# The last two attention units get banks of their own, a VectorE copy and one store queue

## The edit

The transposed weights of the last unit but one go to banks 0 and 1 of `ps_score`, those of the last unit to banks 2 and 3; the outputs of the last unit but one go to banks 0 and 1 of `ps_score` as well. VectorE copies the former's transposed weights in one instruction, where ScalarE had done it in two. The mode product of group 2 is made within the last loop step in the unused halves of `ps_pair`, and that of group 3 after the last outputs. The four stores of the last pair are all issued by ScalarE, where ScalarE and SyncE had issued two each.

```diff
@@ -310,8 +310,11 @@
         ps_u, ps_q = ps_pair[:, 0], ps_pair[:, 1]
         low_products = [ps_out[:, 0, 0:PART], ps_out[:, 0, PART:2 * PART]]
 
-        ps_turned = lambda u: ps_out if u < STEPS - 1 else ps_score
+        ps_turned = lambda u: ps_out if u < STEPS - 2 else ps_score[:, 0:2] if u == STEPS - 2 else ps_score[:, 2:4]
+
+        ps_heads = lambda u: ps_score[:, 0:2] if u == STEPS - 2 else ps_out
         ps_mode = lambda g: ps_score[:, 2 + g % 2]
+        ps_spare = ps_pair[:, :, 2 * PART:4 * PART]
         ps_spectral = lambda g: ps_out[:, g] if g < HEAD_GROUPS else (ps_q, ps_u)[g % 2]
 
         ps_image = [*(ps_score[:, s] for s in range(CHUNK)), ps_out[:, 0]]
@@ -387,6 +390,7 @@
         s_exp = sem("s_exp")
         s_pt = sem("s_pt")
         s_ptc = sem("s_ptc")
+        s_dveturn = sem("s_dveturn")
         s_u = sem("s_u")
         s_uc = sem("s_uc")
         s_out = sem("s_out")
@@ -407,7 +411,7 @@
         s_last = sem("s_last")
         s_lohi = sem("s_lohi")
         s_lodiff = sem("s_lodiff")
-        s_laststore = [sem(f"s_laststore{half}") for half in range(2)]
+        s_laststore = sem("s_laststore")
         s_conv = sem("s_conv")
         s_convc = [sem(f"s_convc{u}") for u in range(2)]
         s_image = sem("s_image")
@@ -426,13 +430,13 @@
                 return x_in[:, pair % LOADS]
             return mixed_fine[:, band, PAIR * j:PAIR * (j + 1)] if seg.length == HALF else mixed_coarse[:, band]
 
-        def store_last(queue, parts):
+        def store_last(queue):
 
             _, band, j = place_of(PAIRS - 1)
             queue.wait_ge(s_outc, STEPS)
-            for part in parts:
+            for part in range(4):
                 dst = fine_out[band][j][CHUNK * part:CHUNK * (part + 1)].rearrange("s q c -> q s c")
-                queue.dma_start(dst, lines(last_ring[QUARTER * part:QUARTER * (part + 1), :])).then_inc(s_laststore[parts[0] // 2], 16)
+                queue.dma_start(dst, lines(last_ring[QUARTER * part:QUARTER * (part + 1), :])).then_inc(s_laststore, 16)
 
         def wait_source(engine, pair):
 
@@ -551,8 +555,7 @@
                     return
                 n, m = places[band]
                 if p == PAIRS - 1:
-                    for half in range(2):
-                        sp.wait_ge(s_laststore[half], 32)
+                    sp.wait_ge(s_laststore, 64)
                 else:
                     sp.wait_ge(s_store[p % 2], stored(p))
                 row = HALF * n + 16 * j
@@ -578,9 +581,7 @@
                     store_columns(u)
                     continue
                 p = pair_with(u)
-                if p == PAIRS - 1:
-                    store_last(sp, (2, 3))
-                else:
+                if p < PAIRS - 1:
                     store_pair(p)
                 if p == last_coarse:
                     load_coarse_attention()
@@ -814,7 +815,9 @@
             def scale_heads(u):
 
                 dve.wait_ge(s_out, u + 1)
-                outs = ps_out[:, :, 0:2 * HEAD_OUT].rearrange("p b (g a) -> p b g a", a=AUG)
+                if u >= STEPS - 2:
+                    dve.wait_ge(s_scaled, u)
+                outs = ps_heads(u)[:, :, 0:2 * HEAD_OUT].rearrange("p b (g a) -> p b g a", a=AUG)
                 by_bank = recip.rearrange("p (b g) -> p b g", b=2)
                 nc.vector.reciprocal(by_bank, outs[:, :, :, CH]).then_inc(s_recip, 1)
                 dve.wait_ge(s_recip, u + 1)
@@ -947,6 +950,10 @@
             for n in range(-4, STEPS):
                 unit_step(n)
 
+            dve.wait_ge(s_u, STEPS - 3)
+            dve.wait_ge(s_pt, STEPS - 1)
+            turned = prob_t[:, (STEPS - 2) % 2].rearrange("p (k upper q) -> p upper k q", upper=2, q=HALF)
+            nc.vector.tensor_copy(turned, ps_turned(STEPS - 2).rearrange("p upper (k q) -> p upper k q", q=HALF)).then_inc(s_dveturn, 1)
             scale_heads(STEPS - 3)
             dve.wait_ge(s_fload[0], 16 * 4)
             add_attention(0).then_inc(s_fres, 1)
@@ -1060,6 +1067,9 @@
                 act.wait_ge(s_mdft, g + 1)
                 if g >= 2:
                     act.wait_ge(s_spec, g - 1)
+                if g == HEAD_GROUPS:
+                    copy(mode_dft[:, g % 2].rearrange("p (b c) i -> p b (c i)", b=2), ps_spare).then_inc(s_mdftc, 1)
+                    return
                 copy(mode_dft[:, g % 2].rearrange("p c i -> p (c i)"), ps_mode(g)).then_inc(s_mdftc, 1)
 
             def copy_tokens(p):
@@ -1139,6 +1149,8 @@
                     copy_spectral(SPECTRAL_COPY_STEPS[n])
                 if pair_at(n, SCALE) is not None:
                     deviations(pair_at(n, SCALE))
+                if n == STEPS - 1:
+                    copy_mode_dft(HEAD_GROUPS)
                 if segment_of(n):
                     exponentials(n)
                 if n in FIRST_WEIGHT_STEPS:
@@ -1179,15 +1191,12 @@
                     copy_mode_dft(MODE_COPY_STEPS[n])
 
             copy_attended(STEPS - 3)
-            copy_transposed(STEPS - 2)
             copy_transposed(STEPS - 1)
             copy_attended(STEPS - 2)
-            copy_mode_dft(HEAD_GROUPS)
+            copy_attended(STEPS - 1)
             copy_mode_dft(HEAD_GROUPS + 1)
-            copy_attended(STEPS - 1)
-            copy_mode_dft(HEAD_GROUPS + 2)
-            store_last(act, (0, 1))
-            for g in range(HEAD_GROUPS + 3, GROUPS):
+            store_last(act)
+            for g in range(HEAD_GROUPS + 2, GROUPS):
                 copy_mode_dft(g)
 
 
@@ -1226,7 +1235,10 @@
                 if g >= 2:
                     pe.wait_ge(s_mdftc, g - 1)
                 for c in range(4):
-                    last = mm(ps_mode(g)[:, PART * c:PART * (c + 1)], mode_w[:, 4 * g + c], dft, start=True, stop=True)
+                    of = ps_mode(g)[:, PART * c:PART * (c + 1)]
+                    if g == HEAD_GROUPS:
+                        of = ps_spare[:, c // 2, PART * (c % 2):PART * (c % 2 + 1)]
+                    last = mm(of, mode_w[:, 4 * g + c], dft, start=True, stop=True)
                 last.then_inc(s_mdft, 1)
 
             def spectral_product(g):
@@ -1305,7 +1317,7 @@
                 pe.wait_ge(s_exp, u + 1)
                 if u == 0:
                     pe.wait_ge(s_firstspec, HEAD_GROUPS)
-                elif u == STEPS - 1:
+                elif u >= STEPS - 2:
                     pe.wait_ge(s_sub, STEPS)
                 elif u >= 2:
                     pe.wait_ge(s_scaled, u - 1)
@@ -1321,7 +1333,12 @@
 
                 g, p = segment_of(u), pair_with(u)
                 pe.wait_ge(s_values, p + 1)
-                pe.wait_ge(s_ptc, 2 * u + 2)
+                if u == STEPS - 3:
+                    pe.wait_ge(s_mdftc, HEAD_GROUPS + 1)
+                if u == STEPS - 2:
+                    pe.wait_ge(s_dveturn, 1)
+                else:
+                    pe.wait_ge(s_ptc, 2 * min(u + 1, STEPS - 1))
                 if u >= 1:
                     pe.wait_ge(s_uc, u)
 
@@ -1347,8 +1364,10 @@
                 g = segment_of(u)
                 pe.wait_ge(s_uc, u + 1)
 
-                if u >= 1:
-                    pe.wait_ge(s_scaled, u)
+                if u == STEPS - 2:
+                    pe.wait_ge(s_dveturn, 1)
+                elif u >= 1:
+                    pe.wait_ge(s_scaled, min(u, STEPS - 2))
                 else:
                     pe.wait_ge(s_wfirst, UNITS)
                 if u == SEGMENTS[4].first:
@@ -1356,9 +1375,9 @@
                 if u == SEGMENTS[5].first:
                     pe.wait_ge(s_wlate, 2 * UNITS)
                 for head in range(HEADS):
-                    if head % 2 == 0:
-                        pe.wait_ge(s_ptc, 2 * min(u + 1, STEPS - 2) + 1 + head // 2)
-                    last = mm(ps_out[:, head // 2, HEAD_OUT * (head % 2):HEAD_OUT * (head % 2 + 1)], u_t[:, u % 2, PART * head:PART * (head + 1)],
+                    if head % 2 == 0 and u + 1 <= STEPS - 3:
+                        pe.wait_ge(s_ptc, 2 * (u + 1) + 1 + head // 2)
+                    last = mm(ps_heads(u)[:, head // 2, HEAD_OUT * (head % 2):HEAD_OUT * (head % 2 + 1)], u_t[:, u % 2, PART * head:PART * (head + 1)],
                               w_out[:, g.weights, head], start=True, stop=True)
                 last.then_inc(s_out, 1)
 
@@ -1367,6 +1386,9 @@
                     scores(n)
                 if segment_of(n - 2):
                     transposed_weights(n - 2)
+                if n == STEPS - 1:
+                    pe.wait_ge(s_uc, STEPS - 3)
+                    mode_dft_product(HEAD_GROUPS)
                 if segment_of(n + 1):
                     queries(n + 1)
                 if pair_at(n, TOKENS) is not None:
@@ -1394,21 +1416,18 @@
 
             transposed_weights(STEPS - 2)
             transposed_weights(STEPS - 1)
-            mode_dft_product(HEAD_GROUPS)
             outputs(STEPS - 3)
             attended(STEPS - 2)
-            mode_dft_product(HEAD_GROUPS + 1)
+            attended(STEPS - 1)
```

(11 more changed lines are left out.)

## The computation

```python
# x: (4, 128, 128, 32) f32
cur, hps = x, []
for _ in range(2):                        # two Haar levels
    w = _dwt2(cur); hps.append(w[..., C:]); cur = w[..., :C]
cur = cur + 0.25 * _axial_mhsa(cur, lp_p)
for l in (1, 0):
    # mix the 3 high bands of this level by mix_ws[l], attention on each
    att = _axial_mhsa(batched, hp_p)
    cur = _idwt2(concatenate([cur, hps[l] + 0.25 * 0.6 ** (1 - l) * att]))

def _axial_mhsa(x, p):                    # 4 heads of 32; along axis 1, then axis 2
    for axis in (1, 2):
        X = _layernorm(x, g, b)
        Q, K, V = X @ wq + bq, X @ wk + bk, X @ wv + bv
        x = (softmax(Q K^T / sqrt(32)) V) @ wp + bp
    return x

# then, along the first image axis:
trend = moving_average(x, 25)
xs = rfft(x - trend)[:64 modes]
y = trend + irfft(einsum('bmnc,cmk->bknc', xs, w_real + 1j * w_imag))
```

## Where the time went without the edit

| | |
|---|---|
| time, median of 3 runs (lowest, highest) | 288.07 us (287.55, 288.66) |
| profiled execution, its own time | 285.87 us |
| span of its slowest core (core 5) | 284.1 us |
| PE, matmul busy | 253.1 us, 89% |
| DVE busy | 223.8 us, 79% |
| ACT busy | 189.1 us, 67% |
| POOL busy | 146.1 us, 51% |
| chain that ended last, by engine | PE 54%, DVE 28%, ACT 7%, issue 5%, DMA 3% |
| L800, DVE, 128x1024 | 1091 ns each |

### Its profile

One profiled execution on the slowest core, in us unless ns is written; L12 is line 12 of the kernel. 1 busy time (PEld: TensorE's weight loads), 2 busy tenths in 40 slices (PEclk: granted clock), 3 DMA queues, 4 the chain that ended last, 5 costly groups with the idle time before them and its releaser, 6 DMA issues.

```text
span 284.1 us, 11411 instructions; the slowest of 8 cores (281.3 to 284.1 us)
## 1 busy us (share of the span) xinstructions
PE 253.1 (89%) x4680; PEld 220.3 (78%) x4680; DVE 223.8 (79%) x356; ACT 189.1 (67%) x378; POOL 146.1 (51%) x230
## 2 busy tenths in 40 slices
PE   0799769898998998999999999999999999978973
PEld 0688758787777787898988887789988888867972
DVE  1895978999995996686677879877777899994672
ACT  1943597778766777766767777866677877766221
POOL 5372543855542655486444637665747575614131
PEclk9999999999997999999999999999999999999999
DMA  7980000351110110101011131212122211122203
GB/s 140 216 145 2 0 5 2 72 109 21 16 15 12 17 16 13 23 12 21 12 23 38 33 58 39 49 37 56 39 51 75 49 33 25 35 60 39 49 30 139
DMA packets 36960, 12.96 MB, mean 46 GB/s; under 512 B 32075, under 2 KB 34635, under 8 KB 36908
## 3 DMA queue, kind: packets, MB, share of 16 engines
q1 hardware_dynamic: 36620, 12.19, 21.6%
q10 hardware_dynamic: 288, 0.03, 0.1%
HBM read 6.71 MB, written 4.19 MB: 38 GB/s over the span
## 4 chain that ended last, share of the span: by engine, by line
PE 54%; DVE 28%; ACT 7%; issue 5%; DMA 3%; SPq 1%; POOL 0%; ACTq 0%; POOLq 0%
PE ps_pair L1272 13%; PE ps_out L1361 11%; PE ps_score L1298 9%; DVE row_max L796 8%; PE ps_pair L1342 7%; DVE prob L800 6%; PE ps_out L1316 4%; DVE by_head L824 4%; ACT prob L1085 2%; PE ps_score L1229 2%; PE ps_pair L1256 2%; DMA narrow_in<-in_narrow 2%; ACT u_t L985 2%; PE ps_score L1424 2%; DVE x_var L812 1%
## 5 line engine op out<-in xcount | busy, mean ns | idle before, releaser
L796 DVE TENSOR_REDUCE row_max<-ps_score 128x16 f32<-128x1024 f32 (+1 forms) x48 | 52.1, 1085 | 17.7 <-PE ps_score L1298 17.5
L1272 PE MATMUL ps_pair<-z_t,w_score 128*128 128x128 f32 x384 | 57.0, 293 | 7.5 <-ACT u_t L985 6.5
L1298 PEld LDWEIGHTS ps_score<-z_t,q_t 32*128 32x128 f32 (+1 forms) x1664 | 47.0, 177 | 17.5 <-issue 15.4
L985 ACT ACTIVATE prob_t<-ps_out 128x512 f32<-128x512 f32 (+2 forms) x64 | 44.0, 714 | 24.2 <-PE ps_out L1316 24.0
L1272 PEld LDWEIGHTS ps_pair<-z_t,w_score 128*128 128x128 f32 x384 | 48.2, 197 | 11.7 <-issue 9.4
L1298 PE MATMUL ps_score<-z_t,q_t 32*128 32x64 f32 (+2 forms) x1664 | 53.1, 267 | 3.2 <-DVE prob L800 3.1
L1361 PE MATMUL ps_out<-w_out,u_t 128*128 128x132 f32 x384 | 52.7, 281 | 1.6 <-ACT prob_t L985 0.8
L800 DVE TENSOR_TENSOR prob<-ps_score,row_max 128x1024 f32<-128x1024 f32 (+1 forms) x48 | 52.4, 1091 | 1.7
L1361 PEld LDWEIGHTS ps_out<-w_out,u_t 128*128 128x128 f32 x384 | 47.4, 192 | 3.9 <-issue 2.7
L1085 ACT ACTIVATE prob<-prob 128x1024 f32<-128x1024 f32 (+1 forms) x48 | 45.1, 940 | 4.5 <-DVE prob L800 4.3
L679 POOL TENSOR_TENSOR head_pairs<-by_head 128x256 f32<-128x256 f32 x47 | 38.1, 811 | 12.2 <-DVE by_head L824 12.1
(11 more groups left out here) (110 smaller groups left out, 295.0 us busy)
## 6 DMA issues: line engine op xcount, KB each, us to landing
x_rows<-in_x SPq DMA_DIRECT2D x8, 256.0 KB, 6.7
fine<-out_ring SPq DMA_DIRECT2D x48, 32.0 KB, 2.0
x_in<-fine SPq DMA_DIRECT2D x24, 64.0 KB, 2.4
out<-row_diffs SPq DMA_DIRECT2D x4, 256.0 KB, 3.1
x_rows<-fine_out SPq DMA_DIRECT2D x12, 64.0 KB, 2.4
fine_out<-out_ring SPq DMA_DIRECT2D x44, 16.0 KB, 1.6
coarse_rows<-low SPq DMA_DIRECT2D x4, 128.0 KB, 3.3
x_rows<-high SPq DMA_DIRECT2D x2, 256.0 KB, 4.6
```

The costliest lines, as they stand in the source:

```text
L796: nc.vector.tensor_reduce(most, src, AX.X, ALU.max).then_inc(s_max, 1)
L985: copy = lambda out, src, scale=1.0: nc.scalar.activation(out, src, ACT.Copy, scale=scale)
L1272: last = mm(out, w_score[:, g.weights, head], tokens, start=True, stop=True)
L1298: last = mm(ps_score[rows, s, to:to + g.length], q_t[chans, u % 2, asking], z_t[chans, p % 2, keys], start=True, stop=True)
```

## On the chip

The kernel now needs 1.1% less time.

The changed kernel takes 285.0 us (median of 6 runs, lowest 283.72) where the kernel before takes 288.1 us. The ratio is 0.9891, 95% interval 0.9861 to 0.9922, which is 2.2 to 4.0 us less. One of the six executions took 297.59 us, with the cores of one die at a granted clock of 0.87 to 0.88, and is left out of the ratio. The profiled execution took 284.51 us.

What follows compares the result with a forecast made beforehand. The prediction took TensorE, then one store-and-load chain, to set the end in the last 30 us. The first image product's 2.2 us, less some 0.1 for trend additions, gave 286.0 us from 288.1, range 284.9 to 287.3.

Steps and rivals of the forecast that it cites:

- The last output product 2.2 us earlier: TensorE's tail: with two mode products moved from ahead of it, the last output product starts near 260.8 instead of 263.00.
- The last ring 2.1 us earlier: Last unit's output in SBUF: ready about 2.1 us before its earlier end at 265.98, following the last output product.
- VectorE's copy as a condition: Last two units: separate banks and VectorE's copy, about 1.1 us, let both transposed copies run side by side, attended products following closely.
- The rows landing 2.7 us earlier: Last store and load: four ScalarE issues end at 266.1, then store 1.56 and load 2.03 us; rows near 269.7, not 272.42.
- SyncE reaching the last two stores 2.2 us late: Kernel before: SyncE reached the last two stores only at 268.19, 2.2 us after the ring was ready.
- The spectral products ending 1.3 us earlier: TensorE's spectral stage: starts 2.2 us earlier, holds one more mode product of 0.9 us, ends about 271.85 instead of 273.15.
- the way to a slower kernel: Four issues hold ScalarE's mode copies, spectral products stall, VectorE's extra copy delays head scaling: about 289.6 us; slower: chance 0.05.
- The first image product 2.2 us earlier, and the end with it: First image product starts near 271.9 instead of 274.05, TensorE the later input; the 2.2 us reach the end nearly whole.
- the 2.1 us predicted: Whole kernel: 2.2 us from the earlier first image product, some 0.1 us lost to interleaved trend additions, giving 286.0 us.

## Afterwards

### Why the prediction was right, and where it wasn't

**The outcome and its cause.** Predicted were 286.0 us, 284.9 to 287.3, faster; measured were 285.0 us, ratio 0.9891 (0.9861 to 0.9922), near the lower edge of the range. The main cause is that the last attention units finish earlier without pushing the spectral products back. Counted on each core from VectorE's last subtraction of the row maximum (the mark below), the last ring (the last unit's output, from which its stores are made) comes at 10.45 us instead of 12.09, and the last output copy (VectorE's last instruction, ahead of the last output store) at 24.63 instead of 26.66 on average. The end of the span comes at 27.95 instead of 30.86: 2.03 of the 2.91 us are gained up to the last output copy, by the change, and 0.89 behind it, which nothing in the prediction is about. Two parts were tried alone. With only the two mode products put behind the outputs, the ring came at 11.51, but the spectral products ended at 20.83 instead of 19.56, and the last output copy at 26.53 (ratio 0.998, 0.9952 to 1.0008). With only the stores moved to ScalarE, the last output copy came at 26.59 (ratio 0.9977, 0.9953 to 1.0). The separate banks were not tried alone. Taken out of the changed kernel one at a time, separate output banks were worth 0.71 us and the stores on one queue 0.52 us at the last output copy. The early mode product was worth 0.28 us and VectorE's copy 0.27; in both runs two cores with longer DMA issues or later rows make half of it or more.

**The last output product 2.2 us earlier: right.** It went from 9.41 to 7.31 us behind the mark, 2.10 us. Own banks are part of it: with the output banks shared again TensorE waited 1.17 us for VectorE's head scaling and started that product at 8.63. The Trainium skill, "PSUM — Partial Sum Buffer", section "PSUM bank collisions raise a hardware error", says to guard PSUM with semaphores by bank and partition quadrant and not by address. By that rule, the shared banks need this wait whatever columns are used; no run here left it out.

**The last ring 2.1 us earlier: too much.** It is 1.64 us. The prediction carried the gain of the last output product on to the ring one for one. With that product earlier, another input ended last: GpSimd's sums of the unit before, which VectorE waits 0.42 us for.

**VectorE's copy as a condition: wrong.** The prediction held that separate banks and VectorE's copy let both transposed copies run side by side, so that the attended products follow closely. It put that copy at 1.1 us, and it took 1.22. With ScalarE making both, the ring came at 10.45 us all the same: the copies lie beside an output product that TensorE makes meanwhile. The last output copy was then 0.27 us later on average, with longer DMA issues and later rows on some cores, and not with a later ring; the kernel took 284.19 us.

**The rows landing 2.7 us earlier: right in kind.** SyncE issues the load of the last rows at 14.4 us behind the mark on core 7, where it was 16.8 on core 5 before: 2.4 us earlier. VectorE's first work on the rows starts at 17.28 us instead of 19.44, on six of eight cores without any wait for the DMA. But the step's reason, SyncE reaching the last two stores 2.2 us late, was only part of it. With only these stores moved, the start stayed at 19.45: SyncE's last load also stands behind the load of the pair before and that pair's stores. Only the earlier ring together with the moved stores brought the rows forward on every core. With the earlier ring and the stores split over both queues again, the last output copy was at 25.15 and up to 26.02. The Trainium skill, "DMA: Bandwidth & Descriptors", section "Issuing engines are not separate DMA queues", says that DMAs from several engines share the same 16 DMA engines, and that starting them on several engines saves only the sequencer's time. The traces agree that sequencer time was what the move saved: with the stores split again SyncE reached its two only 3.0 us behind the end of the ring (core 6), and in the changed kernel each of the four takes 0.35 to 0.88 us to issue (core 3).

**The spectral products ending 1.3 us earlier: wrong, 0.4 us.** The prediction took TensorE's start 2.2 us earlier less 0.9 us for one more product. They end at 19.16 instead of 19.56. The sum of the products was right: with the stores split again they ended at 18.24 on six of eight cores, 1.32 us earlier than before. What it left out was the hold that it had named only as the way to a slower kernel. ScalarE issues four stores for 1.80 to 2.23 us, the next mode copy comes behind them, and TensorE waits for it by that time less 1.30 us on all eight cores, 0.50 to 0.93 us. This also makes the early mode product worth 0.28 us at most and not the 0.9 us of its length: with that product made behind the outputs, TensorE reached the copy later and found it done on six of eight cores.

**The first image product 2.2 us earlier, and the end with it: 1.4 us on the cores that the prediction read.** It starts at 19.13 instead of 21.05 on average, and the last output copy is 2.03 us earlier, which looks like the forecast. But the average before holds two late cores, 0 and 1 (22.63 and 22.21), where a load's issue of 1.81 and 1.93 us stood in front of the last stores. The prediction was worked out on core 5, with the first image product at 20.46 and the last output copy at 25.99; against that core, core 7 of the changed kernel, one of its two slowest, is 1.43 and 1.45 us earlier. The missing 0.7 us comes from the hold on the spectral products. As forecast, TensorE's spectral products now set this start, on seven of eight cores, and the four image products keep their pace (5.5 us from the first one's start to the last output copy, 5.6 before).

**Why the time fell by more than the 2.1 us predicted.** The prediction's sum ended with the output copies and took what lies behind them as unchanged. It is not: from the start of the last output copy to the end of the span core 7 needs 3.03 us, where core 5 needed 4.52, and all cores 3.32 instead of 4.21 on average. So from the one core to the other the tail shrank from 30.51 to 27.57 us, 1.45 us up to that copy and 1.49 behind it, and the total fell into the range partly by luck: one term too large, another not in the sum. What goes with the second term is a packet of the instruction queue. In the kernel before it moved during the output stores on seven of eight cores, in the changed kernel on none. Over the eight kernels that were traced, the 26 cores with such a packet needed 4.16 to 4.99 us for this stretch and the 38 without it 2.96 to 4.15. With the early mode product put back behind the outputs all eight cores had the packet again, and their spans ended 1.52 us later while the last output copy was only 0.28 us later. That the packet is the cause is not shown, nor what moves it.

### What to carry to other kernels

When two chains meet at the end, work out both, and ask of each engine that gets a moved DMA issue what it has to do next: here four issues on ScalarE held a copy that the other chain was waiting for. Moving independent matmuls out of a dependent tail pays only if the results' buffers and the chain that gets the matmuls both have room; the two mode products moved alone, and the stores moved alone, gave nothing clear of noise here. Read the tail on every core from a common mark, since the slowest core of one execution need not be one whose tail is long. And read it to the end of the span: of 2.91 us gained here, 0.89 lay behind the last instruction that the change was about, and would otherwise be credited to it.

### What the runs showed of the hardware that was not expected

Where a packet of the instruction queue falls goes with the time of the transfers around it. With one such packet moving within 1.5 us ahead of or 1 us behind the start of the last output copy, the cores needed 4.50 us on average from there to the end of the span, without it 3.34. Core 5 of the kernel before, with the packet, spent 1.21 us on the issue of the last output store, core 7 of the changed kernel, without it, 0.33 us. Between kernels that differ in a few instructions the packet's place changed, and these spans with it by about 1 us.

The time that an engine's sequencer spends on a DMA issue is not constant. One load of 64 KB took 0.43 us to issue on SyncE in many places and 1.08 to 2.48 us in others. Four stores of 16 KB took 1.72 us on SyncE at best and up to 4.24 us (core 4 with both transposed copies on ScalarE, at 259.32 us); they took 3.77 us on core 4 of the changed kernel, at 254.90 us, where ScalarE issued nothing. On ScalarE they took 1.78 to 2.92 us. In the run with the late mode product core 0 had 2.90 us on SyncE and 2.92 us on ScalarE over the same stretch. What lengthens an issue stays open; no run here separated it.
